# Working out anew the order in which five engines take the pieces of a four-layer graph network

## What was changed

The five order lists are replaced. Every list but TensorE's has the same pieces as before, each as often as before; TensorE's also has the same pieces, while the bank numbers behind them differ. No operation, no buffer, no semaphore and no transfer is added or taken away: the lists were computed again by a scheduler that was given, for the first loads, the landing times seen in a trace. The lists agree in their first entries and then differ over their whole length. On VectorE, `s_b2` moves from place 87 of the list (behind the first four `uO`) to place 42 (just ahead of the first `aA`), and `s_b3` from 88 to 83, and on TensorE the first `u0` has five layer-a flips (`af`) ahead of it where it had six. At the end, TensorE now has sixteen pieces between the last `bs` and the last `bq`, where it had two.

```diff
 PE_ORDER = """
 s_score:0 af:1 s_centre:2 s_rt0:3 ap:45 s_w1_f0_0:0 s_w1_f0_1:1 af:2 ap:30 af:2 s_rt1:1 s_w1_f1_0:2 s_w1_f1_1:1
-ar:4 as:5 ar:2 as:0 aq:3 am:4 ap:15 af:2 aq:0 ar:3 am:4 ap:01 as:5 af:2 pf:3 aq:4 ar:5 pr:0 am:1 as:2 ap:43 af:5
-pf:0 pt:2 pr:1 u0:2 u1:0 u2:3 aq:4 ar:1 am:2 u3:0 pt:4 ap:53 af:1 d0 u4:4 d1 u5:0 d2 d3 u6:2 u7:3 pf:5 d4 d5
-pr:1 d6 d7 u0:4 u1:0 dt:2 pt:3 u2:5 bf:1 u3:4 d0 bp:23 u4:0 d1 u5:1 br:5 d2 d3 bs:4 u6:2 u7:3 pf:0 as:5 d4 d5
-pr:1 d6 d7 ar:4 u0:2 dt:5 u1:3 pt:0 u2:1 d0 bf:4 u3:5 bq:2 u4:0 bp:34 bm:1 d1 u5:2 br:5 aq:3 d2 d3 am:4 bs:1
-u6:0 u7:3 as:5 d4 d5 qf:2 ap:41 u0:5 qh:0 v0:2 v1:3 d6 d7 qr:5 pf:0 bq:5 m0:2 v2:3 bm:5 d0 dt:2 m1:0 m2:5 v3:3
-v4:1 bf:4 pr:2 aq:0 ar:5 v5:3 bp:41 am:0 qf:5 u1:2 u2:1 br:4 u3:0 qh:3 bs:5 pt:4 qr:3 as:4 qt:5 d1 g0:2 g1:3
-m3:5 m4:4 g2:2 w0 m5:3 w1 w2 g3:1 g4:5 v0:2 v1:4 g5:0 w3 w4 w5 v2:3 m0:1 wt:5 m1:2 v3:0 u4:4 m2:1 bq:5 qt:3 v4:2
...
-u0:2 v5:5 u1:4 u2:1 u3:0 d0 u4:3 d1 u5:2 d2 d3 u6:5 qt:4 u7:1 d4 bq:0 d5 g0:3 g1:2 m3:4 bm:5 g2:0 m4:1 m5:3 w0
-w1 w2 g3:2 g4:4 d6 d7 g5:5 w3 qf:1 dt:0 w4 w5 bf:3 qh:2 wt:4 v0:5 bp:01 qr:3 v1:2 v2:4 m0:5 br:0 m1:1 v3:3 bs:2
-m2:5 v4:4 bq:0 v5:1 bm:2 qt:5 g0:3 g1:4 m3:0 m4:1 g2:5 w0 m5:2 w1 w2 g3:3 g4:0 qf:4 w3 g5:5 qh:1 w4 w5 qr:2 v0:3
-wt:0 v1:4 m0:5 v2:1 m1:2 v3:0 m2:3 v4:4 qt:5 v5:2 g0:1 g1:0 m3:3 m4:4 g2:5 w0 m5:1 w1 w2 g3:2 g4:3 w3 g5:0 w4 w5
-wt:5
...
+ar:4 as:5 ar:2 as:0 aq:3 am:4 aq:1 ap:52 af:0 am:3 ap:41 af:0 ar:2 as:5 pf:3 pr:2 ar:1 pf:4 as:0 aq:5 pt:3 pr:2
+am:1 ap:05 u0:4 u1:3 pt:2 u2:1 ar:0 af:5 d0 u3:2 u4:4 d1 u5:0 d2 d3 u6:3 aq:5 d4 u7:1 pf:2 am:4 ap:05 pr:3 d5 d6
+d7 u0:1 u1:2 dt:4 u2:0 u3:5 bf:3 pt:1 af:4 d0 bp:23 u4:1 d1 u5:0 d2 br:4 d3 u6:5 bs:2 u7:3 as:1 pf:0 ar:4 d4 d5
+pr:2 d6 d7 u0:5 u1:3 dt:1 pt:0 u2:4 d0 bf:2 u3:0 bq:1 bp:53 u4:2 bm:4 d1 u5:1 br:0 aq:3 d2 d3 am:5 bs:4 ap:23
+as:0 af:1 u6:5 u7:4 d4 qf:2 ar:3 d5 u0:0 qh:1 v0:2 v1:3 bq:5 qr:4 d6 d7 bm:1 v2:5 dt:2 m0:3 m1:4 bf:1 v3:2 pf:3
+aq:1 u1:4 m2:5 v4:2 bp:10 v5:3 d0 qf:5 pr:0 br:1 am:2 ap:34 bs:1 qh:5 as:0 u2:2 u3:1 qt:3 qr:4 af:5 u4:2 g0:3
+g1:1 m3:4 d1 g2:5 bq:3 m4:1 m5:4 w0 w1 w2 bm:3 g3:5 g4:1 pt:2 v0:4 v1:0 g5:3 w3 w4 w5 v2:2 m0:5 wt:1 m1:3 v3:4
...
+bq:1 wt:3 u5:2 v2:0 bm:4 m0:1 m1:3 v3:5 m2:2 v4:0 d2 d3 v5:1 u6:4 u7:3 qf:2 d4 d5 d6 d7 qh:5 dt:0 qr:1 qt:4 bf:3
+g0:2 g1:5 m3:0 bp:41 g2:3 m4:2 m5:5 w0 br:0 w1 w2 bs:1 g3:4 g4:2 v0:3 v1:5 w3 g5:0 w4 v2:1 w5 m0:4 m1:2 wt:3
+m2:5 v3:0 qt:4 v4:1 bq:3 g0:2 g1:4 bm:5 g2:3 m3:2 v5:4 w0 w1 w2 m4:0 m5:5 g3:2 g4:3 w3 qf:1 g5:4 w4 w5 qh:0 v0:2
+wt:3 qr:5 v1:4 m0:1 v2:0 m1:3 v3:2 m2:5 v4:1 qt:4 v5:3 g0:0 g1:5 m3:2 m4:1 g2:4 w0 m5:0 w1 w2 g3:3 g4:2 w3 g5:5
+w4 w5 wt:4
...
 ACT_ORDER = """
-s_load aT s_w1_f0_hi0 s_w2_f0_hi s_w1_f0_hi1 aT aT s_rt1_hi aV s_w1_f1_hi0 aV s_w1_f1_hi1 s_w2_f1_hi aE aQ aE aM
-aQ aV aT aM aV aT pA aE pF pI aQ pA aM pF pI pS aV aE uI0 uI1 uI2 aQ aT pA uI3 pS aM aV aT uI4 uI5 uI6 uI7 pF pI
-pA dS uI0 uI1 pS uI2 bT uI3 uI4 uI5 uI6 uI7 pF pI dS uI0 uI1 bE pS uI2 bT uI3 bQ uI4 aE uI5 aQ aM qA uI6 uI7 qI
-uI0 pA qH bE vI0 vI1 qE dS bQ pF pI qN mR0 vI2 aE aV mR1 mR2 vI3 vI4 qG bT aQ qA vI5 aM qI uI1 uI2 uI3 qH pS qS
-qE pA mR3 mR4 mR5 qN vI0 vI1 qG wS vI2 mR0 bE vI3 mR1 mR2 bQ qS vI4 vI5 aE uI4 mR3 aQ mR4 qA mR5 qI aM qH wS qE
...
+s_load aT s_w2_f0_hi s_w1_f0_hi0 s_w1_f0_hi1 aT aT s_rt1_hi aV s_w1_f1_hi0 aV s_w2_f1_hi s_w1_f1_hi1 aE aE aQ aM
+aQ aT aV aM aV aT pA pF pI pA aE pF pI aQ pS aM aV uI0 pS uI1 uI2 aT uI3 pA aE uI4 uI5 uI6 aQ uI7 pF pI aM aV dS
+uI0 uI1 pA bT pS uI2 uI3 aT uI4 uI5 uI6 uI7 pF pI dS uI0 uI1 pS bE uI2 bT uI3 bQ aE uI4 uI5 aQ aM qA aV aT uI6
+uI7 qI bE qH vI0 vI1 bQ pA qE dS aE vI2 qN mR0 uI0 bT mR1 vI3 pF pI aQ qA qG mR2 vI4 vI5 uI1 qI aM aV qH uI2 uI3
+qS bE qE aT uI4 mR3 bQ mR4 mR5 qN pA pS vI0 vI1 qG wS vI2 mR0 qA vI3 mR1 aE mR2 qI vI4 vI5 uI5 qS qH aQ uI6 uI7
...
 DVE_ORDER = """
-s_score_weights aB aG jM s_matrices s_project_weights s_rt0 s_w1_f0_lo0 s_w2_f0_lo aB jM aG s_w1_f0_lo1 aB
-s_firsts s_rt1_lo aD aG aD s_w1_f1_lo0 aW s_pick s_w1_f1_lo1 aC s_w2_f1_lo aW aL aC jM aB aY jM aG aL aB aB aD
-aG aG aY aB aA aB pB aW pG aG aD aC aB aL aG aA pB aY pG pO aW p0 p1 p2 aC p3 aD p4 aL pO p0 p1 aA p2 pB p3 aY
-pG uO0 uO1 uO2 aW p4 aG uO3 aD aA pB pG s_b2 s_b3 uO4 uO5 uO6 uO7 pO p0 p1 p2 p3 p4 uO0 dA uO1 bB uO2 bG uO3 bD
-bV uO4 bW uO5 bC jM uO6 aC uO7 pO p0 p1 p2 p3 aW p4 bL dA uO0 bB uO1 bY bG uO2 aL uO3 bD bV bA aY uO4 qB bW qG
-uO5 bC aA jM pB aC pG uO6 qO uO7 aD bL uO0 aL q0 bY q1 q2 vO0 q3 vO1 q4 q5 q6 q7 pO q8 bA q9 vO2 q10 qB q11 dA
-q12 qG bB q13 aY bG vO3 vO4 p0 q14 aW q15 p1 q16 p2 bD q17 bV vO5 q18 p3 aA qO q19 bW p4 pB bC pG jM q0 uO1 q1
...
+s_score_weights aB jM aG s_matrices s_project_weights s_rt0 aB s_w1_f0_lo0 aG jM s_w1_f0_lo1 aB s_w2_f0_lo
+s_firsts s_rt1_lo aD aG s_pick aD s_w1_f1_lo0 s_w2_f1_lo aW jM s_w1_f1_lo1 aC aB aW aG jM aB aC aG aB aB aG aB
+aL aL aY aY s_b2 aA aD pB pG aD aW aA aG pB aC pG aB aG aL pO p0 p1 p2 aW p3 p4 aC pO aY p0 p1 p2 p3 p4 aD aA pB
+pG uO0 aW uO1 uO2 aG aL uO3 s_b3 aY uO4 uO5 uO6 uO7 pO aD aA p0 pB p1 pG p2 p3 uO0 dA p4 bB uO1 bG uO2 uO3 bD bV
+uO4 uO5 bW bC uO6 jM uO7 aC pO p0 aW p1 p2 p3 p4 bL dA uO0 bB uO1 bY bG uO2 aL bD uO3 bV bA aY uO4 qB bW qG uO5
+bC aD aA jM pB aC pG bL qO aW uO6 uO7 bY aL vO0 q0 vO1 q1 q2 q3 q4 q5 bA q6 dA q7 qB q8 bB q9 qG q10 bG q11 vO2
+q12 vO3 aY uO0 pO q13 bD bV vO4 q14 vO5 q15 uO1 q16 bW q17 qO q18 p0 q19 p1 aD p2 bC p3 bL uO2 uO3 q0 p4 q1 aA
...
 POOL_ORDER = """
-s_mask s_rt1_one aR aR aP aR aP aR aP aR pR aR aP pR aP aR pR aP aR pR bR bP bR bP qR pR aP aR qR bR bP qP pR qP
-qR pR qP bR aP aR bP qR pR bR bP aR aP qP qR bR bP pR aP aR qP qR bR bP pR aR qP aP qR bR bP aP pR aR qP qR qP
...
+s_mask s_rt1_one aR aR aR aP aP aR aP aR pR aR pR aP aP aR pR aP aR pR bR bP bR bP qR aP aR pR qR bR bP qP aP pR
+qR qP aR qP pR aP aR bR bP qR bR bP qR pR aR bR aP qP pR bP qP aP qR aR pR aR aP qP bR bP qR aP pR aR bR bP qP
...
 SP_ORDER = """
-xi ji s_load0 xi ji xi s_load1 ji xi ji xi xi xi xi xi ji ji ji ji ji xo xi xo xi ji xo xi ji xo ji xi xo ji xi
-xo xi ji xo xi ji xo xi ji xo xi ji xo xi ji xo xi ji xo xi ji xo xi ji xo ji xi xo ji xi xo xi ji xo xi ji xo
-ji xi xo xi ji xo xi ji xo ji xi xo ji xi xo xi ji xo ji xo xo xo xo xo xo xo xo
+xi ji s_load0 xi ji xi s_load1 ji xi ji xi xi xi xi xi ji ji ji ji ji xo xi xo xi xo xi ji ji ji xo xi xo xi ji
+xo xi ji ji xo xi xo xi ji xo xi ji xo xi ji xo xi ji ji xo xi xo xi ji xo xi ji ji xo xi xo xi ji xo xi ji xo
+xi ji xo xi ji ji xo xi xo xi ji xo xi ji ji xo xi xo ji xo xo xo xo xo xo xo xo
```

More of the change, by code:

```diff
@@ new lines @@
+g2:4 m4:2 w0 w1 m5:1 w2 g3:5 g4:4 ap:30 g5:2 w3 w4 w5 d5 d6 d7 wt:1 u0:5 dt:4 u1:2 u2:0 bf:3 u3:1 af:4 bp:52 d0
+u4:3 d1 br:0 u5:4 d2 bs:1 d3 u6:2 u7:5 as:3 pf:0 ar:4 d4 d5 pr:1 u0:3 bq:0 d6 d7 bm:4 u1:2 dt:5 pt:1 u2:0 bf:3
+u3:4 d0 bp:51 u4:3 d1 u5:2 qf:0 d2 d3 br:4 aq:1 u6:5 bs:3 qh:4 u7:0 v0:1 qr:2 v1:3 am:4 as:5 m0:0 v2:2 bq:1 d4
+m1:5 bm:3 v3:4 m2:1 v4:0 ap:52 v5:3 af:1 d5 d6 d7 u0:4 u1:0 dt:1 u2:3 qf:2 bf:5 aq:1 qh:5 pf:2 qr:5 am:1 qt:2
+pr:5 u3:4 bp:10 g0:2 d0 g1:5 w0 g2:2 m3:0 m4:1 w1 m5:5 br:2 w2 g3:3 bs:0 g4:4 pt:1 v0:2 g5:5 w3 v1:3 w4 w5 v2:1
@@ new lines @@
+m0:0 wt:4 m1:5 v3:2 ar:3 ap:04 m2:1 bq:3 d1 qt:5 v4:2 bm:1 v5:3 g0:0 g1:4 m3:5 m4:1 as:2 d2 d3 ar:3 w0 g2:0 m5:4
+w1 w2 qf:5 g3:1 g4:2 af:3 u4:0 g5:4 qh:1 w3 w4 w5 qr:3 aq:5 wt:2 v0:4 v1:1 am:0 m0:3 v2:5 m1:2 v3:4 ap:10 u5:3
+m2:2 v4:5 v5:4 u6:3 u7:0 pf:1 d4 d5 pr:2 d6 d7 u0:5 qt:4 dt:3 u1:0 pt:1 g0:2 bf:4 g1:3 m3:5 m4:1 bp:42 g2:5 m5:3
+w0 w1 w2 br:0 g3:1 g4:5 u2:3 bs:2 u3:4 g5:0 w3 w4 w5 as:1 ar:5 af:2 d0 wt:3 u4:0 d1 bq:4 u5:2 d2 d3 bm:1 aq:5
+u6:3 u7:4 pf:0 am:2 ap:51 pr:3 d4 d5 d6 d7 qf:4 u0:2 dt:0 u1:3 qh:1 bf:5 v0:4 qr:0 bp:21 pt:5 v1:3 v2:4 m0:0
@@ new lines @@
+br:5 m1:1 v3:2 bs:3 m2:0 v4:4 as:5 ar:1 u2:3 u3:0 v5:2 af:1 d0 u4:4 d1 u5:3 d2 d3 u6:5 u7:1 bq:0 pf:2 d4 d5 bm:4
+pr:3 qt:0 aq:5 d6 d7 g0:1 g1:4 m3:0 dt:2 g2:5 m4:3 m5:1 bf:4 w0 qf:0 bp:25 w1 w2 qh:4 br:3 g3:1 g4:0 pt:2 v0:5
+bs:4 g5:3 qr:1 w3 w4 w5 v1:2 v2:0 wt:4 am:3 m0:5 m1:1 v3:2 v4:4 m2:0 as:3 ap:51 v5:2 u0:0 u1:4 u2:3 u3:2 ar:0
+af:1 d0 qt:5 d1 g0:0 g1:5 m3:4 m4:3 bq:2 g2:0 m5:1 w0 bm:5 w1 w2 g3:4 g4:3 aq:2 u4:0 g5:1 w3 w4 w5 am:5 qf:4
+wt:2 ap:31 u5:0 d2 d3 qh:5 v0:2 v1:4 qr:0 m0:1 v2:3 m1:5 v3:2 u6:4 u7:0 pf:1 m2:5 v4:3 pr:2 v5:4 d4 d5 d6 d7
@@ new lines @@
+pt:0 u0:5 dt:1 u1:3 u2:2 bf:4 u3:0 qt:1 bp:53 af:4 g0:2 g1:1 m3:0 m4:4 d0 br:3 g2:5 m5:2 bs:1 w0 w1 w2 g3:0 g4:4
+as:3 ar:5 u4:2 g5:1 w3 bq:0 w4 w5 bm:4 d1 wt:3 u5:1 d2 d3 aq:5 u6:0 u7:2 pf:4 am:3 ap:15 qf:0 d4 pr:2 d5 d6 d7
+qh:4 v0:3 dt:1 qr:5 v1:0 bf:2 v2:4 m0:1 bp:32 pt:5 m1:0 v3:5 u0:2 br:3 m2:1 v4:0 bs:4 v5:5 as:3 ar:2 u1:1 u2:4
+u3:0 af:5 d0 d1 u4:2 u5:3 d2 d3 u6:1 u7:5 pf:4 bq:0 qt:2 d4 pr:3 bm:1 g0:0 g1:5 m3:2 m4:3 aq:1 w0 g2:0 m5:2 w1
+w2 g3:1 g4:5 am:3 g5:0 w3 qf:4 w4 w5 pt:2 ap:15 qh:0 wt:3 v0:4 v1:2 d5 qr:1 v2:5 m0:3 d6 d7 m1:0 m2:4 dt:1 v3:2
@@ new lines @@
+v4:3 bf:5 u0:0 u1:4 bp:15 v5:2 u2:3 u3:0 af:4 br:1 d0 u4:5 bs:2 d1 as:3 ar:4 u5:1 qt:0 d2 d3 g0:2 g1:5 m3:4 m4:0
```

(94 more changed lines are left out.)

237 lines of the change are left out of this document (61 added, 176 removed).

## What the kernel has to compute

```python
x = x + relu(softmax(where(adj > 0, leaky(src + dst), NEG_BIG)) @ Wh)     # layer a: Wh = layernorm(x) @ W
x = x + relu(relu(xf @ W1[idx] + b1[idx]) @ W2[idx] + b2[idx])            # layer p/u/d: idx = argmax(router)
x = x + softmax(where(mask, leaky(a1 + a2), .. + NEG_INF)) @ hidden + bias # layer b
x = x + sum over top 2 of weight * expert_out(e)                          # layer q/v/m/w: 6 experts,
#   h1 = relu(x @ w1), h2 = relu(h1 @ w2), expert_out = h2 @ w3, router = softmax(relu(x @ r1) @ r2)
```

## Where the time went without the edit

| | before |
|---|---|
| median of 3 runs | 1371.62 us (1370.85 to 1374.22) |
| profiled execution, its own time | 1373.6 us |
| its span in the trace | 1371.5 us |
| TensorE busy | 1323.2 us, 96% of the span |
| VectorE busy | 1067.3 us, 78% |
| ScalarE busy | 871.0 us, 64% |
| GpSimd busy | 289.6 us, 21% |
| mean granted TensorE clock | 0.986 of full |
| share of the last-ending chain on TensorE | 93% |

### One profiled run, no edit

How to read it: one execution, slowest core, us unless ns; L and a number is a source line. 1 busy time by engine, 2 the same in 40 slices (tenths; PEclk the granted TensorE clock), 3 DMA queues, 4 the chain that set the end, 5 groups by cost and what they waited for, 6 DMA issues and landing times.

```text
span 1371.5 us, 24816 instructions
## 1 busy us (share of the span) xinstructions
PE 1323.2 (96%) x6854; PEld 960.1 (70%) x6854; DVE 1067.3 (78%) x3649; ACT 871.0 (64%) x2152; POOL 289.6 (21%) x788
## 2 busy tenths in 40 slices
...
## 3 DMA queue, kind: packets, MB, share of 16 engines
...
## 4 chain that ended last, share of the span: by engine, by line
PE 93%; DVE 3%; ACT 2%; issue 1%; DMA 0%; POOL 0%; ACTq 0%; POOLq 0%; DVEq 0%
PE f_out L794 12%; PE bank L682 12%; PE bank L685 11%; PE bank L683 11%; PE f_out L682 5%; PE bank L644 4%; PE bank L593 4%; PE bank L714 4%; PE f_out L685 4%; PE f_out L683 4%; PE bank L765 3%; PE bank L631 2%; PE bank L742 2%; PE bank L702 2%; PE bank L666 2%; PE bank L578 2%
## 5 line engine op out<-in xcount | busy, mean ns | idle before, releaser
L1106 ACT ACTIVATE f_hi<-bank 128x512 fp32r<-128x512 f32 x256 | 150.9, 600 | 135.5 <-PE bank L685 134.7
L1478 DVE SCALAR_TENSOR_TENSOR f_lo<-bank,f_hi 128x512 fp32r<-128x512 f32 x256 | 171.6, 681 | 37.4 <-ACT f_hi L1106 36.4
L794 PE MATMUL f_out<-f_gated,w_full 128*128 128x512 f32 x384 | 184.6, 594 | 1.2 <-DVE f_gated L1505 1.2
L1505 DVE TENSOR_TENSOR f_gated<-f_relu,bank 128x512 f32<-128x512 f32 x192 | 126.5, 680 | 57.2 <-PE bank L765 26.1
L1136 ACT ACTIVATE f_relu<-bank,b_f 128x512 f32<-128x512 f32 x192 | 130.5, 687 | 61.0 <-PE bank L685 49.3
L1494 DVE SCALAR_TENSOR_TENSOR f_lo<-bank,f_hi 128x512 fp32r<-128x512 f32 x192 | 131.0, 684 | 30.2 <-ACT f_hi L1125 28.7
L682 PE MATMUL bank<-p_hi,w_f_hi 128*128 128x512 f32 x256 | 149.9, 586 | 0.0
L1125 ACT ACTIVATE f_hi<-bank 128x512 fp32r<-128x512 f32 x192 | 114.4, 599 | 55.3 <-PE bank L685 50.9
L682 PE MATMUL f_out<-f_hi,w_f_hi 128*128 128x512 f32 x256 | 116.7, 456 | 0.0
L794 PEld LDWEIGHTS f_out<-f_gated,w_full 128*128 128x128 f32 x384 | 70.1, 190 | 46.7 <-issue 34.0
L685 PE MATMUL f_out<-f_lo,w_f_hi 128*128 128x512 f32 x256 | 101.8, 398 | 0.1
...
## 6 DMA issues: line engine op xcount, KB each, us to landing
...
```

The lines of the kernel that those rows point to most:

```text
L794: M(f1_out[:, :], w3_full[:, columns(e)], turn(f1["gated"], n)[:, :], start=False, stop=e == E1 - 1).then_inc(f1["down_done"], 1)
L1106: S.activation(turn(f0["hi"], n)[:, :], bank_of["u", c, g][:, :], ACT.Relu)\
L1478: V.scalar_tensor_tensor(turn(f0["lo"], n)[:, :], bank_of["u", c, g][:, :], 0.0, turn(f0["hi"], n)[:, :].bitcast(F32), ALU.max, ALU.subtra ...
L1505: V.tensor_tensor(turn(f1["gated"], n)[:, :], turn(f1["relu2"], n)[:, :], bank_of["g", e, g][:, :], ALU.mult).then_inc(f1["gated_ready"], 1)
```

## Measured

Run time went down by 0.72%.

The new lists take 1362.38 us, the median of 4 runs (1360.31 to 1364.51), against 1372.12 us (1370.85 to 1374.22) for the old ones in 4 runs. The ratio is 0.9928, with a 95% interval of 0.9908 to 0.9948.

A forecast was written before the change was run, and what follows sets the result against it. The prediction took TensorE to bound the kernel, leaving gains only at the two ends: 1371.6 - 3 - 1.5 - 4 = 1363 us. It predicted 1364 us, between 1354 and 1374 us.

The forecast's parts named there:

- 3 us for a wait in the first 100 us: First mixture's first down matmul: 4.8 us wait for the late bias matrix, prepared 45 places earlier; 3 us saved.
- 1.5 us for the clock there: First 100 us: matmuls running at a higher clock save 1 to 2 us more, entered as 1.5 us.
- 4 us for a wait at the end: Last attention probabilities' flip: most of its 5.3 us wait for ScalarE's softmax removed by sixteen pieces ahead; 4 us saved.
- the wait for the router's parts: At the end: the router's 3.9 us wait stays, with twenty VectorE steps ahead and little to fill it.
- ahead of the first router: First 100 us: bias preparation is only moved, so part of the 4.8 us wait returns before the first router.
- The middle: From 100 to 400 us: TensorE is busy 298.63 of 300 us, so a new order can add nothing.
- The named danger: Middle: 0.3 us new wait in each of 32 groups loses 10 us, about 1373 us; chance of slower 0.14.

## Looking back

### Why the prediction was right, and where its terms were off

The prediction was 1364 us (1354 to 1374), faster by both ends, from 3 us for a wait in the first 100 us, 1.5 us for the clock there and 4 us for a wait at the end; 1362.38 us were measured. The direction and the two places were right. That the total came so near is in part luck, because a loss and a gain that it put at nothing nearly cancelled. The main cause of the 10 us is the removal of two single waits of TensorE, one at each end of the kernel: by timed kernels each end's change is worth about 6 us, and the rest of the new head gives a part back.

**The end: predicted 4 us, measured about 6 us.** TensorE had waited 5.3 us for the last softmax of the second attention, with two pieces of work between the last score matmul and the transposes that need that softmax. The new list has sixteen pieces there and the wait is gone. With the old end put behind the new lists the kernel took 1368.56 us, 0.47% above the new lists (6.4 us, by the intervals 3 to 10), and the wait was back with 5.4 us. By the work that TensorE had done, the new lists win 6.3 us of their 11.1 us of span behind 1200 us. The 4 us for the wait were about right: from 1300 us on TensorE is idle for 11.2 us instead of 14.9 us, 3.7 us less, in part because the wait for the router's parts grew from 3.9 to 4.9 us where the prediction had it stay. What the prediction put at nothing is the clock: in the old end it was at half (1.2 of 2.4 GHz) from 1324.0 to 1330.8 and from 1354.7 to 1358.1 us, with TensorE busy for 7.0 us in them; in the new one only from 1342.6 to 1346.0 us, with 2.5 us busy. Half of the difference is 2.3 us. All eight traces agree: 6.3 to 9.2 us busy at half in the four with the old end, 2.5 to 4.5 us in the four with the new one.

**The bias matrix: predicted 3 us for the wait and 1.5 us for the clock, measured 6.0 us together (4 to 8).** The first down matmul of the first mixture had waited 4.8 us for a matrix that VectorE prepared late. With that one piece moved forward in the old lists the kernel took 1365.32 us, 0.44% less than before (6.0 us). With it moved back in the new lists it took 1368.03 us, 0.44% more than the new lists. The mechanism was as predicted: in the trace with the piece moved forward in the old lists TensorE's idle time in the first 100 us fell by 3.0 us and the time busy at the recorded half clock by 3.9 us, worth 2.0 us. Part of the wait did come back, 1.4 us, but ahead of layer a's destination rows and not ahead of the first router. The preparation itself is short, eight VectorE operations of 0.2 to 0.3 us (not six, as the description of the lists has it). That this is why so little came back is likely, but not shown. The 4.5 us lie inside the interval, so the times do not show this term to be wrong.

**The rest of the new head: not in the prediction, costs about 4 to 5 us.** The new VectorE list puts five blocks of norm statistics between the first score addition and the first row maximum, and the new ScalarE list two softmaxes ahead of the first copy of transposed probabilities. TensorE then waits 8.0 us in one piece where it had waited 2.8 us. With the new head but the bias late, TensorE had done 50.7 us of work at 100 us, against 55.2 us in the old lists. The prediction compared the waits of the old trace and never looked in the new lists for a wait that the old did not have. That this order of statistics alone is to blame was tested and did not hold: with the first maximum moved forward the kernel took 1361.34 us, the same within the interval, and the wait stood one piece later (7.30 us), behind ScalarE's order. That both orders together are to blame is argued from the trace; no kernel changed both.

**The middle: predicted 0, about 2.5 us gained.** The named danger, a new wait in each of the 32 groups, did not come. From 150 to 1200 us the work done in 1050 us was 1047.4, 1047.6 and 1047.2 us in the three traces with the old middle (the kernel before, the one with the early bias, the one with the new end), and 1049.8, 1050.3, 1050.1 and 1049.8 us in the four with the new one. So the difference belongs to the lists and not to one execution. It is not in the waits that the trace names (some 5 us in the middle of either), and no kernel isolated which neighbours in the list bring it; it stays open.

The sum of the ledger by work done: 6.3 us for the bias (57.0 against 50.7 us at 100 us, of which 1.4 us is an earlier landing of the first weights, 8.4 against 9.8 us) less 4.5 us for the rest of the head, 3.0 us between 100 and 1200 us (4.8 - 1.8), 6.3 us behind; that is the 11.1 us of the two spans. The prediction's 8.5 us came near because an unpriced loss and an unpriced gain nearly cancelled.

**How sure.** The two ends rest on timed kernels in both directions, each with an interval of 2 to 4 us either way; the new lists themselves were timed four times. The split at the joints is less sure: the old lists with the new head up to 150 us took 1375.22 us, slower than before, since the joint itself brought new waits and a stretch at the low clock, and the old lists with the new end gained only 3.4 us, with new waits at their joint too. The split of the head rests on single traces, whose first 100 us scatter by up to 3 us; all that it compares had their first rise of the clock late, between 28.5 and 30.7 us.
